# Both signs on the activations, the convolution by token halves, and softplus operands in PSUM, in an eight-core hybrid megakernel

## The chip, the cores and the metric

The kernel runs on all 8 cores of one Trainium2 chip, one program on every core. Two cores share one of the four sequences: both compute all of it except the last layer, of which each computes its own tokens. There is no exchange between cores. The metric is the device time in microseconds of the slowest core.

## The reference

Eight residual blocks on x of 4 x 512 tokens x 256 channels, each behind a layer norm: state-space, FFN, attention ("local"), the same FFN, latent attention, a modulated MLP, shared-key attention, the modulated MLP. The change touches the first block and the FFN. Cut to them:

```python
# state-space block, INNER = 512 channels in 8 heads of 64
projected = einsum('bld,cd->blc', hidden_states, in_proj_w)
conv_out = silu(b + sum_k w[:, k] * shifted(projected, k))   # 4 causal taps
gate = sigmoid(einsum('bld,cd->blc', hidden_states, gate_proj_w))
X = conv_out.reshape(batch, seqlen, NHEADS, HEADDIM)
dt = softplus(einsum('blhp,hp->blh', X, dt_w) + dt_b)
a = exp(dt[..., None] * A)
u = dt[..., None] * B * X
s = _diag_ssm_scan(a, u)                # s_t = a_t * s_(t-1) + u_t
y = C * s + D * X
out = einsum('blc,dc->bld', y.reshape(batch, seqlen, INNER) * gate, out_proj_w)

# FFN (twice, with the same weights), HIDDEN = 256, INTER = 1024
x = fwht(x * SU_ug) / SCALE             # Walsh-Hadamard over 256
x_up = x @ W_up.T * (Wscale_ug[:INTER] * SCALE)
x_gate = x @ W_gate.T * (Wscale_ug[INTER:] * SCALE)
x = silu(x_gate) * x_up
x = fwht(x * SU_dp) / SCALE             # over 1024
x = x @ W_down.T * (Wscale_dp * SCALE)
```

## The kernel before

All engines walk one list of stages, `PLAN` (`make_plan`, L229), and each emits its own part of a stage in that order; semaphores carry the dependencies. Each engine runs its own queue strictly in order, so the order of the stages, and that of the calls inside one stage, decides what waits behind what. Tokens are worked in two halves of 256 (s = 0, 1), channels on the partitions where a product needs it. Three single PSUM banks (`row`, a ring whose owners `make_ring` fixes), two double ones (`score`) and `pv` hold all products.

**Start.** x is normalized by halves (`var`, `norm`; GpSimd makes the reciprocal root by `pow`), turned to channels on TensorE (`nT_`, L708), and copied from PSUM to `nT` by ScalarE (L1461).

**State-space stage** (`ssm`, one function on each engine). TensorE projects both halves of the four blocks of 128 channels into four banks (`conv_banks`, L701). For each block ScalarE makes the fourth tap with the bias (`tap`, L1585, 512 wide, into `exact`), VectorE adds three shifted taps (L1398), each behind the one before, ScalarE applies Silu (L1590) and the skip D*X (`skip`, L1594). TensorE sums the eight heads' dt (L1036) between the four gate products. VectorE and ScalarE make softplus on 8 partitions (L1404 to L1422, L1627 to L1632), with operands in the SBUF tiles `soft` and `soft2`. TensorE spreads dt over the channels (`to_heads`, L1062), ScalarE makes the decay exp(dt*A) (`decays_of`, L1608), VectorE makes u, scans, and combines with skip and gate (L1427, L1429, L1432, L1434), a chain of four for each block; TensorE projects each block into `score0` (`to_out`, L1071). The trace calls the large tiles of this stage `stacks`.

**Folds.** The Hadamard transform of 256 is two stages: over 128 partitions by a product with `had`, and a butterfly over the two channel blocks. Both are folded into the up and gate weights: `fold_wide` (L983) makes, for each of eight pieces of 512 columns, a product of two pairs, with `had` or `had_minus`, and ScalarE writes it to `wide` with the sign vector as scale (L1574). The folds alternate between `row0` and `pv`. Two are issued ahead of `to_heads(0)`, four among the blocks, two behind. The down weights have three butterflies on GpSimd (`combine`, under `prepare`, L1677) and a product `fold_down` (L997), scaled by VectorE (L1373).

**Behind the stage.** VectorE adds the output (L1131), normalizes both halves (L1154), and drains the down-folds; TensorE turns half 0 (L708), ScalarE copies it, and `hid` (L701 up, L961 gate) follows eight times, with tanh (L1558) and gating (L1341, L1345). When the last two folds are issued and drained, GpSimd begins to clear tiles (L1677 MEMSET).

## Time and profile before

| | us |
|---|---|
| median of 3 runs (748.07 to 749.91) | 748.37 |
| the profiled execution, its own time | 749.79 |
| its span, first to last instruction, slowest core (core 3) | 748.0 |
| TensorE busy | 639.4 |
| VectorE busy | 403.7 |
| ScalarE busy | 282.3 |
| GpSimd busy | 140.6 |
| spans of the eight cores | 741.6 to 748.0 |
| granted TensorE clock, mean of core 3, as a share of full | 0.883 |

Times of rows are microseconds from the start of the span. In a timeline row the first number is the start, the second the time from the first start to the last end of the instructions merged in it, x4 their count, and in brackets stands how long the engine idled before and what ended that. An fp32 product shows as two passes, so x4 is a product of two pairs. PEld is the load of weights. The granted clock is 1.00 at 2.4 GHz and 0.50 at 1.2 GHz.

### The profile page before, as it was taken

How to read it: one execution, taken by the hardware profiler on the slowest of the kernel's cores; microseconds unless marked ns; L12 is line 12 of the kernel's file. 1: busy time of each engine (PE TensorE's matmuls, PEld its weight loads, DVE VectorE, ACT ScalarE, POOL GpSimd, SP SyncE). 2: the span in 40 equal slices, each digit the busy share in tenths (PEclk: the TensorE clock that was granted, in tenths of full speed). 3: DMA queues.
4: the chain of work that ended last, by engine and by line, in shares of the span. 5: the costliest groups of instructions: out<-in, count | busy, mean ns of one | idle time of the engine just before them, and what ended most of it. 6: DMA issues, size and time to landing. Idle time of an engine off the chain costs nothing.

```text
span 748.0 us, 10710 instructions; the slowest of 8 cores (741.6 to 748.0 us)
## 1 busy us (share of the span) xinstructions
PE 639.4 (85%) x4010; PEld 379.8 (51%) x4010; DVE 403.7 (54%) x845; ACT 282.3 (38%) x457; POOL 140.6 (19%) x233
## 2 busy tenths in 40 slices
PE   7999986769999999769988779998975999844988
PEld 5346865324444478633444448644863244431567
DVE  2675435659888443448872622481324787444412
ACT  2732121136677831212766132045200277520620
POOL 3605011212461101021130311020001112140100
PEclk9989987669999999955999779979986599976999
DMA  8840005420100000642117005000404000234000
GB/s 242 215 129 1 0 13 63 59 27 2 61 4 2 3 0 1 77 70 25 58 32 86 1 2 71 14 3 5 61 0 62 3 2 2 34 50 45 3 1 14
DMA packets 27635, 28.83 MB, mean 39 GB/s; under 512 B 8264, under 2 KB 24136, under 8 KB 26944
## 3 DMA queue, kind: packets, MB, share of 16 engines
q1 hardware_dynamic: 26512, 25.66, 19.5%
q0 software_dynamic: 1072, 2.49, 2.1%
q8 instruction: 32, 0.52, 0.3%
q14 instruction: 19, 0.16, 0.1%
HBM read 13.64 MB, written 0.26 MB: 19 GB/s over the span
## 4 chain that ended last, share of the span: by engine, by line
PE 69%; DVE 16%; DMA 5%; ACT 4%; issue 3%; SPq 1%; POOL 1%; DVEq 0%; ACTq 0%
PE pv L901 10%; PE score L877 10%; PE row L701 9%; PE row L826 8%; PE score L701 8%; PE score L961 6%; DVE peaks L1284 6%; PE row L979 6%; DMA stacks<-part 2%; PE row L708 2%; DMA stacks<-peak_part 2%; PE row L912 2%; PE score L966 1%; DVE exact L1398 1%; SPq L682 1%
## 5 line engine op out<-in xcount | busy, mean ns | idle before, releaser
L1284 DVE TENSOR_REDUCE peaks<-row 128x1 f32<-128x512 f32 (+3 forms) x352 | 199.2, 616 | 54.8 <-PE row L826 32.5
L1525 ACT ACTIVATE probs<-score 128x1024 f32<-128x1024 f32 (+1 forms) x168 | 165.1, 984 | 88.9 <-PE score L877 62.9
L826 PE MATMUL row<-stacks 96*128 96x512 bf16 (+3 forms) x352 | 123.1, 416 | 31.0 <-DMA stacks<-part 21.6
L877 PE MATMUL score<-stacks 99*128 99x256 bf16 (+1 forms) x672 | 110.4, 280 | 10.0 <-DMA stacks<-peak_part 9.5
L901 PE MATMUL pv<-probs,values 128*17 128x256 f32 (+1 forms) x1344 | 103.5, 381 | 6.0 <-ACT oT L1546 4.1
L877 PEld LDWEIGHTS score<-stacks 99*128 99x128 bf16 x672 | 59.8, 101 | 64.8 <-issue 46.4
L826 PEld LDWEIGHTS row<-stacks 96*128 96x128 bf16 x352 | 36.3, 105 | 71.7 <-DVE peaks L1284 39.6
L701 PE MATMUL score<-nT,wide 128*128 128x256 f32 x240 | 60.8, 400 | 4.6 <-DVE exact L1189 3.0
L1677 POOL TENSOR_TENSOR peak_rest<-peak_rest,peak_part 8x128 f32<-8x128 f32 x44 | 18.4, 418 | 244.9 <-ACT peak_rest L1538 244.8
L1341 DVE SCALAR_TENSOR_TENSOR silu_g<-silu_g,score 128x512 f32<-128x512 f32 x28 | 19.2, 687 | 74.9 <-ACT silu_g L1562 37.5
L701 PEld LDWEIGHTS score<-nT,wide 128*128 128x128 f32 x240 | 47.2, 201 | 14.6 <-issue 8.1
L901 PEld LDWEIGHTS pv<-probs,values 128*17 128x17 f32 x1344 | 22.4, 95 | 63.2 <-issue 38.5
L1677 POOL TENSOR_TENSOR rstd<-veps,minus_half 128x2 f32<-128x2 f32 x16 | 11.3, 706 | 223.6 <-DVE veps L1139 223.6
L979 PE MATMUL row<-wide,stacks 128*128 128x256 f32 x224 | 49.6, 380 | 0.8 <-DVE rest L1215 0.8
L1537 ACT ACTIVATE peak_part<-row 8x128 bf16<-8x128 f32 x44 | 11.7, 265 | 96.0 <-PE row L858 96.0
L1308 DVE RECIPROCAL recip<-row 128x8 f32<-128x8 f32 x44 | 9.0, 204 | 71.8 <-PE row L912 71.8
L961 PE MATMUL score<-nT,wide 128*128 128x256 f32 x192 | 46.7, 379 | 0.0
L979 PEld LDWEIGHTS row<-wide,stacks 128*128 128x128 f32 x224 | 42.4, 190 | 6.8 <-DVE rest L1215 1.2
L961 PEld LDWEIGHTS score<-nT,wide 128*128 128x128 f32 x192 | 36.5, 190 | 5.0
L1558 ACT ACTIVATE silu_g<-score,ff_scale 128x256 f32<-128x256 f32 x32 | 13.4, 471 | 62.2 <-PE score L961 62.2
L708 PE MATMUL row<-ident,nrm 128*128 128x128 f32 x64 | 12.8, 334 | 25.8 <-DVE nrm L1154 18.7
L701 PE MATMUL row<-nT,small 128*128 128x256 f32 (+1 forms) x96 | 32.6, 501 | 1.4 <-ACT nT L1461 1.4
(186 smaller groups left out, 770.6 us busy)
## 6 DMA issues: line engine op xcount, KB each, us to landing
stacks<-part SPq DMA_DIRECT2D x81, 128.0 KB
stacks<-peak_part SPq DMA_DIRECT2D x132, 2.0 KB
stacks<-in_ff_ug SPq DMA_DIRECT2D x1, 2048.0 KB, 15.7
stacks<-part POOLq DMA_DIRECT2D x15, 128.0 KB, 4.7
stacks<-in_ff_down SPq DMA_DIRECT2D x1, 1024.0 KB, 9.9
wide<-in_mod_in SPq DMA_DIRECT2D x1, 1024.0 KB, 8.7
wide<-in_mod_up SPq DMA_DIRECT2D x1, 1024.0 KB, 11.5
wide<-in_mod_down SPq DMA_DIRECT2D x1, 1024.0 KB, 13.9
```

The costliest lines, as they stand in the source:

```text
L701: last = nc.tensor.matmul(dst, w, v, start=i == 0, stop=i == len(pairs) - 1)
L708: last = nc.tensor.transpose(by_half(b)[:, c, t * P:t * P + P], src[:, t0 + t, c * P:c * P + P], ident[:, :])
L826: last = nc.tensor.matmul(b.t[:, 0:keys - k0], queries(l, s, g)[0:STACK, h, t * P:t * P + P], keys_of(l)[0:STACK, head_of_keys(kind, h), k ...
L877: last = nc.tensor.matmul(bt[:, c, q0:], keys_of(l)[0:STACK + 3, head_of_keys(kind, h), kt * P:kt * P + P], queries(l, s, g)[0:STACK + 3, ...
L901: last = nc.tensor.matmul(b.t[32 * c:32 * c + VW, q0:H], values_at(l)[:, kt, hk, :], probs[:, n % 2, c, q0:], start=kt == 0, stop=kt == la ...
L912: last = nc.tensor.transpose(b.t[:, t * P:t * P + P], oT[:, q % 2, t * P:t * P + P], ident[:, :])
L961: last = nc.tensor.matmul(b.t[:, 0, ts], gate_w[i][:, k, o], src[:, k, cols], start=k == 0, stop=kind != "modulated" and k == DK - 1)
L979: last = nc.tensor.matmul(by_half(b)[:, t, :], hidden[s][:, j, t * P:t * P + P], down_w[i][:, j, :], start=j == 0, stop=j == FJ - 1)
L1284: ins = nc.vector.tensor_reduce(peaks[:, m // 4 % 2, h % 4, t:t + 1], b.t[:, 0:keys], AX.X, ALU.max, negate=True)
L1341: link(nc.vector.scalar_tensor_tensor(gate, gate, 1.0, b.t[:, 0, :], ALU.add, ALU.mult))
L1525: nc.scalar.activation(probs[:, n % 2, :, q0:], b.t[:, :, :].rearrange("p a (b t) -> p (a b) t", b=2)[:, :, q0:], ACT.Exp, scale=(8.0 if M ...
L1677: op(*args, **more).then_inc(*sig.next(key))
```

## The change

Three parts.

**Both signs on the activations.** A product with `had` is now made of each weight piece alone (`fold_wide`: one matmul instead of two), and ScalarE only copies it. The butterfly over the two channel blocks and the signs go onto the turned activations of both FFNs: ScalarE writes block 0 times its sign into `nT` (`turned_out`), and VectorE makes difference and sum with block 1 (`both_signs`); `hid` waits for VectorE instead of ScalarE. `folds` is put in another order, so that `hid` waits only for the folds of its columns, four of which are now issued behind the output products.

**Convolution by halves.** A new stage `conv` stands behind each half's `nT`. Half 0 goes to the two `score` banks, half 1 (with three tokens of the other) to the single ones and `pv`; taps are 256 wide, and Silu works in place.

**Softplus in PSUM.** The exponential e lies in `row1` and the logarithm in `pv`. On ScalarE `gates(0)` and `skip(2)` move from ahead of the last Silu to behind the softplus, and the preparation of the signs on VectorE moves behind dt.

The core of the diff:

```diff
-    plan += [("nT", 0, s) for s in range(HALVES)] + [("ssm", 0)]
+    plan += [(name, 0, s) for s in range(HALVES) for name in ("nT", "conv")] + [("ssm", 0)]
...
-        conv_banks = [(b, b.t[:, :]) for b in single] + [(score[1], score[1].t[:, 1, :])]
+        soft_e, soft_ln = single[1].t[0:SSM_HEADS, :], pv.t[0:SSM_HEADS, :]
+        def conv_bank(s, c):
+            if s == 0:
+                return score[c // 2], score[c // 2].t[:, c % 2, 0:H]
+            b = [*single, pv][c]
+            return b, b.t[:, 0:H + TAPS - 1]
...
-        folds = [(w, k, n) for w in range(2) for k in range(DK) for n in range(2)]
+        folds = [(w, k, n) for n in range(2) for w in range(2) for k in range(DK)]
...
# TensorE
-                            for u in range(len(folds) - 2, len(folds)):
-                                pe.wait_ge(*fold_bank(u).act.at(("fold", u)))
-                            pe.wait_ge(*ring("nT", l, s).act.at(("nT", l, s)))
+                            pe.wait_ge(*turned(l, s))
+                    if kind == "ffn":
+                        for u in range(4 * (j // 2) + 2, 4 * (j // 2) + 4):
+                            pe.wait_ge(*fold_bank(u).act.at(("fold", u)))
...
-                    product(b.t[:, :], [(had[:, :], stage_ug[:, w, 0, cols]),
-                                        ((had, had_minus)[k][:, :], stage_ug[:, w, 1, cols])])\
+                    nc.tensor.matmul(b.t[:, :], had[:, :], stage_ug[:, w, k, cols], start=True, stop=True)\
                         .then_inc(*b.fill(("fold", i), "act"))
...
+                def conv(l, s):
+                    if s == 0:
+                        pe.wait_ge(*ssm_w_in.at("all"))
+                    pe.wait_ge(*ring("nT", l, s).act.at(("nT", l, s)))
+                    cols = slice(s * (H - TAPS + 1), T if s else H)
+                    for c in range(CT):
+                        b, dst = conv_bank(s, c)
+                        if s:
+                            b.wait_free(pe)
+                        product(dst, [(ssm_in[:, k, c * P:c * P + P], nT[:, k, cols]) for k in range(DK)])\
+                            .then_inc(*b.fill(("conv", s, c), "dve"))
...
# VectorE
+                def both_signs(l, s):
+                    if MIXED[l] != "ffn":
+                        return
+                    b, a, d = ring("nT", l, s), nT[:, 0, tokens(s)], nT[:, 1, tokens(s)]
+                    dve.wait_ge(*signed.at((l, s)))
+                    link(nc.vector.scalar_tensor_tensor(d, by_half(b)[:, 1, :], ff_minus[:, :], a, ALU.mult, ALU.add))
+                    nc.vector.scalar_tensor_tensor(a, by_half(b)[:, 1, :], ff_sign[:, 1:2], a, ALU.mult, ALU.add)\
+                        .then_inc(*b.dve.next(("nT", l, s)))
...
-                    z, r, e, u = soft[:, 0, :], soft[:, 1, :], soft2[:, 0, :], soft2[:, 1, :]
+                    z, r, e, u = soft[:, 0, :], soft[:, 1, :], soft_e, soft2[:, 1, :]
...
-                    nc.vector.tensor_tensor(dt8, r, z, ALU.add).then_inc(*dt_ready.next(l))
+                    nc.vector.tensor_tensor(dt8, soft_ln, r, ALU.add).then_inc(*dt_ready.next(l))
...
# ScalarE
+                def tap(s, c):
+                    b, v = conv_bank(s, c)
+                    act.wait_ge(*b.filled.at(("conv", s, c)))
+                    nc.scalar.activation(sx[:, c, tokens(s)], v[:, s * (TAPS - 1):], ACT.Identity, bias=ssm_vec[:, 0, c:c + 1],
+                                         scale=conv_w[:, c, TAPS - 1:TAPS]).then_inc(*conv_tap.next((s, c)))
...
+                def turned_out(l, s):
+                    b = ring("nT", l, s)
+                    if MIXED[l] != "ffn":
+                        evacuate(b, ("nT", l, s), nT[:, :, tokens(s)])
+                        return
+                    act.wait_ge(*b.filled.at(("nT", l, s)))
+                    act.wait_ge(*ssm_dve.at("signs"))
+                    nc.scalar.activation(nT[:, 0, tokens(s)], by_half(b)[:, 0, :], ACT.Identity, scale=ff_sign[:, 0:1])\
+                        .then_inc(*signed.next((l, s)))
```

How it moves the instructions at two places. The first is TensorE from the last dt products (L1036) to the second output product. Before, L701 with `row` or `pv` is a fold, L1062 the broadcast of dt, L1071 the output product:

```order
12 L1036 MATMUL row<-stacks,dt_w 8x512 x2
13 L701 MATMUL score<-nT,small 128x512 x2
14 L701 MATMUL row<-stacks 128x512 x2
15 L701 MATMUL pv<-stacks 128x512 x2
16 L1062 MATMUL row<-oT,part 128x512 x2
17 L701 MATMUL row<-stacks 128x512 x2
18 L701 MATMUL pv<-stacks 128x512 x2
19 L1062 MATMUL row<-oT,part 128x512
20 L1071 MATMUL score<-small,stacks 128x256 x4
```

In the changed kernel the fold is L999, the broadcast L1069, the output product L1078, the down-fold L1007:

```order
10 L1069 MATMUL row<-oT,part 128x512 x2
11 L999 MATMUL row<-stacks 128x512
12 L1069 MATMUL row<-oT,part 128x512
13 L999 MATMUL pv<-stacks 128x512
14 L1069 MATMUL row<-oT,part 128x512
15 L1078 MATMUL score<-small,stacks 128x256 x4
16 L999 MATMUL row<-stacks 128x512
17 L1078 MATMUL score<-small,stacks 128x256 x4
18 L999 MATMUL pv<-stacks 128x512
19 L1078 MATMUL score<-small,stacks 128x256 x8
```

No fold stands ahead of the first broadcast any more, and one matmul instead of two or four ahead of the others; four folds stand behind the output products, where two pairs did.

The second place is VectorE behind the state-space stage, up to the gating of the first FFN product. Before:

```order
59 L1154 TENSOR_SCALAR nrm<-x,mv,rstd 128x256 x4
60 L1373 SCALAR_TENSOR_TENSOR wide<-row,ff_sign,stacks 128x256 x4
61 L1341 SCALAR_TENSOR_TENSOR silu_g<-silu_g,score 128x512
62 L1345 SCALAR_TENSOR_TENSOR stacks<-score,ff_scale,silu_g 128x256 x2
63 L1373 SCALAR_TENSOR_TENSOR wide<-row,ff_sign,stacks 128x256 x2
```

In the changed kernel (L1163 normalizes, L1392 drains the down-folds, L1189 and L1190 are the two signs, L1360 gates):

```order
61 L1163 TENSOR_SCALAR nrm<-x,mv,rstd 128x256 x4
62 L1392 SCALAR_TENSOR_TENSOR wide<-row,ff_sign,stacks 128x256 x4
63 L1189 SCALAR_TENSOR_TENSOR nT<-row,ff_minus,nT 128x256
64 L1190 SCALAR_TENSOR_TENSOR nT<-row,ff_sign,nT 128x256
65 L1360 SCALAR_TENSOR_TENSOR silu_g<-silu_g,score 128x512
```

The two instructions that the first FFN product waits for stand behind both halves' normalization and four drains of down-folds.

## Rows read from the trace of the kernel before

**Rows 1.** The page: granted clock in 40 slices of the span, and the chain by engine

```profile
PEclk9989987669999999955999779979986599976999
...
PE 69%; DVE 16%; DMA 5%; ACT 4%; issue 3%; SPq 1%; POOL 1%; DVEq 0%; ACTq 0%
```

**Rows 2.** DMA issues (last number: us to landing), and timeline of the convolution

```profile
small<-in_ssm_in SPq DMA_DIRECT2D x1, 512.0 KB, 7.5
...
2.12 0.43 SPq L1783 DMA_DIRECT2D small<-in_ssm_in  x1
...
17.86 6.76 DVE L1398 SCALAR_TENSOR_TENSOR exact<-row,conv_w,exact 128x511 f32<-128x511 f32 x9 [7.33 <-ACT exact L1585]
...
26.88 0.63 ACT L1590 ACTIVATE stacks<-exact 128x512 f32<-128x512 f32 x1
```

**Rows 3.** Timeline of the softplus

```profile
25.87 5.43 POOL L1677 TENSOR_TENSOR wide<-stacks 128x512 f32<-128x512 f32 x4
...
29.06 0.89 DVE L1404 TENSOR_SCALAR decay<-decay 128x4 f32<-128x4 f32 x1 [2.21 <-ACT decay L1624]
...
29.87 0.73 DVE L1410 TENSOR_SCALAR hT<-row,dt_b 8x512 f32<-8x512 f32 x1
...
32.08 1.28 ACT L1629 ACT_TABLE_LOAD   x1
32.10 0.42 DVE L1417 TENSOR_SCALAR heads_out<-heads_out 8x512 f32<-8x512 f32 x1 [0.51 <-ACT heads_out L1627]
...
34.35 0.68 DVE L1422 TENSOR_TENSOR oT<-hT 8x512 f32<-8x512 f32 x1 [0.41 <-ACT hT L1632]
...
36.45 0.69 ACT L1608 ACTIVATE stacks<-row,decay 128x512 f32<-128x512 f32 x1 [0.69 <-PE row L1062]
```

**Rows 4.** Waits from 0 to 66 us (total, times, longest), timeline of the blocks

```profile
ACT stacks L1608 <- PE row L1062: 9.6, 4, 5.9
...
37.25 0.75 DVE L1427 SCALAR_TENSOR_TENSOR stacks<-row,ssm_vec,stacks 128x512 f32<-128x512 f32 x1 [2.22 <-ACT stacks L1608]
...
47.38 0.75 DVE L1427 SCALAR_TENSOR_TENSOR stacks<-row,ssm_vec,stacks 128x512 f32<-128x512 f32 x1 [3.05 <-ACT stacks L1608]
...
54.92 0.69 DVE L1434 SCALAR_TENSOR_TENSOR stacks<-stacks 128x512 f32<-128x512 f32 x1
...
57.59 0.69 DVE L1131 TENSOR_TENSOR x<-x,score 128x512 f32<-128x512 f32 x1 [1.57 <-PE score L1071]
```

**Rows 5.** Timeline behind the stage, up to the first FFN product

```profile
59.90 1.88 PE L701 MATMUL pv<-stacks 128*128 128x512 f32 x4
...
61.61 1.88 PE L997 MATMUL row<-wide,stacks 128*128 128x512 f32 x4
...
62.32 2.25 DVE L1154 TENSOR_SCALAR nrm<-x,mv,rstd 128x256 f32<-128x256 f32 x2 [0.26 <-POOL rstd L1677]
62.43 0.95 POOL L1677 MEMSET small<- 128x1024 f32 x1
...
64.49 1.77 DVE L1373 SCALAR_TENSOR_TENSOR wide<-row,ff_sign,stacks 128x256 f32<-128x256 f32 x4
...
64.82 1.96 PE L701 MATMUL score<-nT,wide 128*128 128x256 f32 x8 [0.89 <-ACT nT L1461]
```

**Rows 6.** Windows: from:to, us, busy (x count) of PE, PEld, DVE, ACT, POOL; granted clock, DMA share, GB/s

```profile
37.30:39.20 1.90, 0.00 (x0) 0.00 (x0) 1.86 (x2) 1.89 (x4) 0.00 (x0) 0.58 1.03 336
39.20:44.40 5.20, 5.17 (x6) 2.18 (x7) 4.93 (x7) 1.47 (x2) 0.00 (x0) 0.50 0.98 307
...
98.80:101.80 3.00, 0.39 (x3) 0.03 (x1) 2.08 (x9) 0.84 (x2) 0.79 (x2) 1.00 0.00 0
102.50:109.30 6.80, 6.19 (x14) 4.23 (x15) 1.08 (x3) 1.41 (x3) 1.01 (x1) 0.50 0.07 17
```

**Rows 7.** Timeline, layer 3: the turn of half 1, and its first product

```profile
277.69 0.63 PE L708 MATMUL row<-ident,nrm 128*128 128x128 f32 x4
...
281.61 1.89 PE L701 MATMUL score<-nT,wide 128*128 128x256 f32 x8
```

139 lines of the change are left out of this document (66 added, 73 removed).

## The prediction

> **What bounds the kernel now.** I read the page's chain first: TensorE carries 69% of it, VectorE 16% [rows 1]. So a microsecond counts only where TensorE runs or waits for something on that chain, and I followed the timeline of the slowest core where the change works, from 7 to 102 us. Four things are to be seen there.
>
> - Convolution: VectorE works twelve 512-wide taps without a gap from 17.86 us (nine of them in 6.76); the last one releases ScalarE's last Silu at 26.88, which ends at 27.51 [rows 2].
> - Softplus: a serial chain through VectorE and ScalarE ends with dt at 35.03 (34.35 + 0.68); the first decay factor starts at 36.45 [rows 3].
> - Four channel blocks: each takes VectorE some 3.56 us (37.25 to 40.81), but blocks three and four start late, because ScalarE's decays wait 9.6 us in all for TensorE's broadcast L1062, which is queued behind weight folds, and VectorE waits for the decays: block three starts at 47.38, 3.05 us late [rows 4]. Block four is a further 1.15 us late (47.38 + 3.56 = 50.94 against 55.61 - 3.52 = 52.09) and ends at 54.92 + 0.69 = 55.61; the output half arrives for the addition at 57.59 [rows 4].
> - Tail: TensorE finishes the last folds and the first two down-folds (starts at 59.90 and 61.61, 1.71 us for four passes, so 0.43 a pass), turns the rows and starts the first FFN product at 64.82 [rows 5]. From there it is busy without a break to 98.8, so the start of that product is the number that counts.
>
> **The change, part by part.** The sum is made on the slowest core of one execution, which took 749.79 us with a span of 748.0; the median shown, 748.37, is 1.4 lower, and the difference is applied to it.
>
> 1. Convolution by halves. The first half's products can start when the projection weights have landed, at 2.12 + 7.5 = 9.6 us [rows 2], instead of after both halves have been turned. Eight 256-wide products at the half clock that the same place has now (0.43 a pass, two passes each) end near 15; VectorE can start near 11.7. It then has 24 taps of 256 instead of 12 of 512. A 512 tap costs 6.76 / 9 = 0.75; the nearest 256-wide rows are 1.77 / 4 = 0.44 each, back to back [rows 5]. Since each tap waits for the one before, I take 0.49, with bounds of 0.44 and, with 0.1 for each release, 0.55. 24 x 0.49 = 11.8 against 9.0 us, plus 0.3 of gaps: end at 23.8 to 24.3 instead of 26.86. ScalarE, whose taps are doubled too, has its last Silu done near 25.4. Gain 2.1 us; bounds 1.2 (taps of 0.55) and 2.6 (taps of 0.44, where ScalarE's own queue of eight taps, a table load and two skips ends it).
>
> 2. Softplus. The small negation L1404 lasts 0.89 us here for 4 columns and ends at 29.95; GpSimd's butterfly steps, 1.36 us each from 25.87, end at 27.2, 28.6 and 29.9 [rows 3]. I read it as held by the step that runs; GpSimd's steps do not move, so an earlier negation gets through near 27.2. Then r and z (0.66 + 0.68), the exponential 0.72, a table load 1.28, a dummy, Ln 0.63, the last addition 0.68: dt near 32.4 instead of 35.03. Three instructions change memory. Reading PSUM, an 8x512 instruction takes 0.73 (L1410); the same form between SBUF tiles took 0.42 (L1417) [rows 3]. So u = e + 1 costs 0.3 more, which lies under the 1.28 us table load: nothing. The page "VectorE: DVE Perf Modes", section "Why PSUM operands drop a tier", of the Trainium skill says that an fp32 operand in PSUM takes away the double rate, which speaks against this part; the trace agrees with 0.73 against 0.42. "ScalarE: Activation LUTs", section "Step-by-step", says that ScalarE writes PSUM faster than SBUF; no row of this profile has such a pair.
>    Then ScalarE is the bound, not dt: it now does the table load for tanh, the gates of two blocks (1.0) and a skip (0.71) ahead of the first decay. Ln ends at 31.6; + 1.3 + 0.2 + 1.0 + 0.7 puts the first decay at 34.9 instead of 36.45 and block one at 35.6 instead of 37.25: gain 1.65, less than the 2.6 of dt.
>
> 3. Blocks. TensorE issues the broadcasts ahead of single folds, so blocks run back to back: 35.6 + 4 x 3.56 = 49.8 instead of 55.61. Gain 5.8 in all, of which 4.2 is waits.
>
> 4. TensorE's granted clock. Between the gates and the first output product TensorE has now only two 0.86 us folds and four broadcasts (8 rows of weights) in some 9 us. Now, a stretch with one fold and two such broadcasts is followed by clock 0.50 from about 37.6 to 44.4 [rows 6]. I expect the half level from about 35 until TensorE has been steadily busy for some microseconds, 45 to 48.5. At that level an output product takes 3.4 us instead of 1.7. The queue of to_out 0 (from 41.7), fold, to_out 1, fold, to_out 2 then ends near 51, not 49.8, and the addition comes at 52.2 (bounds 51.0 with a full clock, 53.0). Gain at this point 5.4 of 57.59.
>
> 5. The fold's halving. Eight products go from 1.72 to 0.86 us: 6.9 us of TensorE. Only four of them now stand behind the output products. From the addition (A), TensorE would be through the folds, two down-folds and the turn at A + 6.35. But the product no longer waits for a copy on ScalarE. VectorE must add both signs, and in its queue that stands behind the second half's normalization and four down-fold instructions. From rows: first half normalized A + 4.7; second A + 4.75 to A + 7.1, because its two instructions take 2.25 us instead of 0.73 while GpSimd's memset runs [rows 5] (same order, so the same collision); four down-folds 1.77: A + 8.9; two sign instructions of 256, 0.48 each and some 0.1 of releases: first product at A + 9.95. Now it is at A + 7.23. Loss 2.7. So the first product comes at 62.15, 2.7 us earlier than now.
>
> 6. That leaves TensorE idle for 3.6 us (A + 6.35 to A + 9.95) ahead of its longest dense stretch. Idle for 3.0 us (98.8 to 101.8) is followed by 6.8 us at clock 0.50 [rows 6]. Half level costs half of the time that it covers of busy work: 3.4 us gives 1.7, 6 us gives 3.0. I take 2.1; bounds 0 and 3.1.
>
> 7. The other FFN. In layer 3 the second half is turned at 277.69, during which one hidden product is still ahead; the product that needs it starts at 281.61 [rows 7]. The copy now is done at 279.2. With VectorE behind tanh and its own 1.57 us of gating, the signs are done near 281.3: just hidden, 0 to 0.3. In layer 3's first half VectorE gets 0.95 us amid the attention row maxima: 0.1 to 0.5. Together 0.4. In layer 1 the second half has ten microseconds to spare: nothing.
>
> Sum: -5.4 + 2.7 + 2.1 + 0.4 = -0.2, so 748.2.
>
> **Rivals.** A measurement of this kernel can tell about 0.3% (2.2 us) from no change.
>
> *A, the forecast:* the stage gains 5 us and the hand-over to VectorE with the clock behind it takes them back: 748.2. For it: the 2.25 us collision and the half clock after a 3 us idle stand in the profile. Against: the clock's moment is not certain. Chance 0.50.
>
> *B, gain kept:* the level stays full before the first FFN product, or the collision with the memset does not come. Without 2.1 of clock and with A at 51.4: -6.2 + 2.7 + 0.4 = -3.1, 745.3; with a shorter VectorE queue as well, 744.5. For it: the work taken off TensorE is real and the page's clock line reads 9 in the slice behind an idle of 0.89 us in the same place [rows 1, 5]. Against: the idle is four times as long. Chance 0.29.
>
> *C, slower:* the half level outlasts the block stage, because the new order spreads TensorE's work so thin between 31 and 50 us. If it lasts past 50 us instead of 48.5, to_out 2 and 3 run at half as well: the addition comes at 54.7, the first product at 64.65 (-0.2), then 2.1 to 3.1 and 0.4: 750.7 to 751.7. It decides from the point where the level is still 0.5 when block three is ready at 46.3 and does not rise by 50. For it: half levels of over 20 us do occur later in this kernel, where the page's clock line reads 5 for two slices of 18.7 us [rows 1]. Against: between 39.2 and 44.4 continuous work brought it back [rows 6]. Chance 0.21, with small mishaps of the same sign.
>
> The change also might not do what it says: only 4 of the 8 halved folds lie where TensorE is the bound, so "one product per weight" could be worth nothing; that is in A.
>
> **How the numbers follow.** The likeliest case gives 748.2. Low end 744.7: A at 51.0, no clock loss. High end 751.0: into C. By the page's first line the spans run from 741.6 to 748.0 us with the same code (I take it: the half levels fall differently on each); a shift of some microseconds can redraw that by one or two, and the range takes it in. A's own range is 746.2 to 750.3. Faster 0.30, same 0.50, slower 0.20.
>
> **What would show it.** Right, step by step: last Silu done near 25.4; block one at 35.6 with ScalarE, not TensorE, before it; no wait of VectorE for decays in blocks three and four; clock 0.5 from about 35 to 45 or more; addition near 52; second normalization again over 2 us; a TensorE idle of over 3 us ahead of the first FFN product, ended by VectorE's L1190, and clock 0.5 behind it. Wrong: first product before 60 us, or full clock behind it (then B); half clock beyond 50 us (then C); or waits for L1189 in attention of more than 1 us.

## The result: 1.3% slower, by a clock level that the trace of before does not have

The changed kernel took 758.76 us in the median of four executions (754.91, 762.38, 755.14, 771.13), the kernel before 748.22 on the same chip. The ratio is 1.0126, 95% interval [1.0091, 1.016]. It is formed over executions in which the two dies agree (where these are too few it stands as "none formed" below); medians and the counts of cores take all. The profiled execution took 754.91 us.

The list of cores, span and mean granted clock, is where to start:

```profile
core 0: 750.5 us, clock 0.861
core 1: 753.1 us, clock 0.859
core 2: 744.4 us, clock 0.882
core 3: 741.5 us, clock 0.885
core 4: 742.1 us, clock 0.887
core 5: 743.2 us, clock 0.882
core 6: 744.0 us, clock 0.882
core 7: 742.7 us, clock 0.883
```

Six cores are somewhat faster than those of the kernel before (741.6 to 748.0 us), two are 7 to 10 us slower than the rest's 743. The same windows on cores 1 and 2 (columns as in [rows 6]) show what sets them apart:

```profile
core 1 of [0, 1, 2, 3, 4, 5, 6, 7], span 753.1 us
...
8.00:12.00 4.00, 3.53 (x16) 3.10 (x17) 2.53 (x7) 1.69 (x3) 0.65 (x1) 1.00 1.01 303
14.00:30.00 16.00, 16.00 (x38) 6.98 (x37) 12.12 (x27) 12.37 (x19) 13.07 (x11) 0.81 0.86 232
...
46.00:60.00 14.00, 13.55 (x40) 8.08 (x38) 8.14 (x24) 3.39 (x6) 4.34 (x5) 0.81 0.00 0
...
176.00:190.00 14.00, 13.22 (x118) 5.65 (x118) 13.79 (x28) 10.19 (x16) 2.25 (x7) 1.00 0.01 2
```

```profile
core 2 of [0, 1, 2, 3, 4, 5, 6, 7], span 744.4 us
...
14.00:30.00 16.00, 13.73 (x37) 5.39 (x35) 12.19 (x23) 11.78 (x18) 14.84 (x12) 1.00 0.91 241
...
176.00:190.00 14.00, 12.20 (x103) 5.87 (x104) 12.51 (x25) 7.43 (x10) 4.68 (x6) 1.00 0.12 39
```

From 12.5 us core 1's TensorE is granted 0.81 of its speed wherever core 2's is granted 1.00, half-speed stretches apart, and full speed again only at 172 us. Core 0 does the same from 12.3 us; cores 2 to 7 never do. The cost, read at one line, the third L1377 addition to the residual (core 3 first, then core 1):

```profile
288.76 0.69 DVE L1377 TENSOR_TENSOR x<-x,row 128x512 f32<-128x512 f32 x1 [4.43 <-PE row L990]
```

```profile
298.11 0.69 DVE L1377 TENSOR_TENSOR x<-x,row 128x512 f32<-128x512 f32 x1 [4.43 <-PE row L990]
```

Core 1 is 9.4 us late there, although at the first addition (L1140) it was 1.7 us ahead of core 3 (51.78 against 53.52).

**The prediction's steps on core 3**, which answers to [rows 2 to 5]. Timeline of the changed kernel:

```profile
24.72 0.62 ACT L1619 ACTIVATE stacks<-stacks 128x512 f32<-128x512 f32 x1
...
31.96 0.68 DVE L1442 TENSOR_TENSOR oT<-pv,hT 8x512 f32<-8x512 f32 x1
...
35.59 0.75 DVE L1452 SCALAR_TENSOR_TENSOR stacks<-row,ssm_vec,stacks 128x512 f32<-128x512 f32 x1 [2.18 <-ACT stacks L1637]
...
46.26 0.75 DVE L1452 SCALAR_TENSOR_TENSOR stacks<-row,ssm_vec,stacks 128x512 f32<-128x512 f32 x1
...
49.09 0.69 DVE L1459 SCALAR_TENSOR_TENSOR stacks<-stacks 128x512 f32<-128x512 f32 x1
...
53.52 0.69 DVE L1140 TENSOR_TENSOR x<-x,score 128x512 f32<-128x512 f32 x1 [3.33 <-PE score L1078]
...
58.26 2.25 DVE L1163 TENSOR_SCALAR nrm<-x,mv,rstd 128x256 f32<-128x256 f32 x2 [0.26 <-POOL rstd L1715]
58.37 0.95 POOL L1715 MEMSET small<- 128x1024 f32 x1
...
60.42 1.77 DVE L1392 SCALAR_TENSOR_TENSOR wide<-row,ff_sign,stacks 128x256 f32<-128x256 f32 x4
62.23 0.48 DVE L1189 SCALAR_TENSOR_TENSOR nT<-row,ff_minus,nT 128x256 f32<-128x256 f32 x1
62.75 0.48 DVE L1190 SCALAR_TENSOR_TENSOR nT<-row,ff_sign,nT 128x256 f32<-128x256 f32 x1
...
63.28 1.99 PE L711 MATMUL score<-nT,wide 128*128 128x256 f32 x8 [3.32 <-DVE nT L1190]
```

The last Silu ends at 25.34 (forecast 25.4, before 27.51), dt at 32.64 (32.4), block one starts at 35.59 (35.6) and the four follow without a wait to 49.78 (49.8). The addition comes at 53.52, 0.5 us outside its bounds (52.2, at most 53.0): VectorE waits 3.33 us for the output products, although the half-speed stretch ends at 48.1, inside the forecast of 45 to 48.5. The first FFN product comes 9.76 us behind it (9.95): the 2.25 us beside the memset came back, and TensorE waited 3.32 us for L1190 (3.6).

And the clock, first on core 3, then on core 4:

```profile
34.60:48.00 13.40, 13.40 (x19) 5.55 (x19) 11.96 (x14) 5.54 (x9) 0.00 (x0) 0.50 0.76 250
63.30:98.00 34.70, 34.38 (x160) 29.30 (x160) 14.32 (x33) 5.68 (x14) 3.69 (x3) 1.00 0.00 1
```

```profile
34.60:44.60 10.00, 9.73 (x14) 3.90 (x14) 9.41 (x11) 4.69 (x8) 0.00 (x0) 0.50 0.87 286
46.00:60.00 14.00, 11.75 (x43) 7.23 (x41) 11.45 (x26) 4.06 (x7) 5.17 (x6) 1.00 0.00 0
62.00:65.00 3.00, 3.00 (x9) 2.37 (x8) 0.00 (x0) 0.00 (x0) 2.78 (x3) 0.50 0.00 0
66.00:98.00 32.00, 31.15 (x147) 26.44 (x145) 14.78 (x36) 6.21 (x15) 0.00 (x0) 1.00 0.00 1
```

On core 4 both half-speed stretches are where steps 4 and 6 put them; on core 3, whose rows the sum was made from, the second one does not come. So the question is the 0.81 level: what brings it, and is it the change's doing?

### The profile page after: what moved, and what is told of

Read it like the earlier page. It is cut to its first block, busy times and chain, and to the rows that moved or that the text cites. A ratio compares the mean times of both kernels' runs of the same rounds, so it can differ in the third digit from the quotient of the medians.

```text
span 753.1 us, 10721 instructions; the slowest of 8 cores (741.5 to 753.1 us)
## 1 busy us (share of the span) xinstructions
PE 650.8 (86%) x3994; PEld 387.8 (52%) x3994; DVE 409.3 (54%) x865; ACT 282.3 (37%) x461; POOL 140.6 (19%) x233
## 4 chain that ended last, share of the span: by engine, by line
PE 71%; DVE 14%; DMA 5%; ACT 4%; issue 3%; SPq 2%; POOL 1%; DVEq 0%; ACTq 0%
PE pv L911 10%; PE score L711 10%; PE score L887 9%; PE row L836 9%; PE row L711 8%; PE score L972 6%; PE row L990 6%; DVE peaks L1303 6%; DMA stacks<-part 2%; DMA stacks<-peak_part 2%; PE row L718 2%; PE row L922 2%; PE score L977 1%; PE score L1078 1%; SPq L692 1%
## 5 line engine op out<-in xcount | busy, mean ns | idle before, releaser
L887 PE MATMUL score<-stacks 99*128 99x256 bf16 (+1 forms) x672 | 108.2, 276 | 9.7 <-DMA stacks<-peak_part 9.2
L711 PE MATMUL score<-nT,wide 128*128 128x256 f32 x240 | 64.5, 418 | 5.4 <-DVE exact L1208 3.0
L1360 DVE SCALAR_TENSOR_TENSOR silu_g<-silu_g,score 128x512 f32<-128x512 f32 x28 | 19.3, 688 | 83.3 <-ACT silu_g L1583 45.8
L711 PEld LDWEIGHTS score<-nT,wide 128*128 128x128 f32 x240 | 49.5, 211 | 16.6 <-issue 7.2
L990 PE MATMUL row<-wide,stacks 128*128 128x256 f32 x224 | 52.7, 396 | 0.8 <-DVE rest L1234 0.8
L972 PE MATMUL score<-nT,wide 128*128 128x256 f32 x192 | 50.6, 403 | 0.0
L990 PEld LDWEIGHTS row<-wide,stacks 128*128 128x128 f32 x224 | 44.5, 199 | 7.7 <-DVE rest L1234 1.2
L972 PEld LDWEIGHTS score<-nT,wide 128*128 128x128 f32 x192 | 39.3, 204 | 6.3
L711 PE MATMUL row<-nT,small 128*128 128x256 f32 (+2 forms) x84 | 29.5, 513 | 2.1 <-ACT nT L1486 2.1
L718 PE MATMUL row<-ident,nrm 128*128 128x128 f32 x64 | 11.9, 318 | 21.1 <-DVE nrm L1163 14.0
```

Of the source, the lines that this page charges most:

```text
L711: last = nc.tensor.matmul(dst, w, v, start=i == 0, stop=i == len(pairs) - 1)
L718: last = nc.tensor.transpose(by_half(b)[:, c, t * P:t * P + P], src[:, t0 + t, c * P:c * P + P], ident[:, :])
L887: last = nc.tensor.matmul(bt[:, c, q0:], keys_of(l)[0:STACK + 3, head_of_keys(kind, h), kt * P:kt * P + P], queries(l, s, g)[0:STACK + 3, ...
L972: last = nc.tensor.matmul(b.t[:, 0, ts], gate_w[i][:, k, o], src[:, k, cols], start=k == 0, stop=kind != "modulated" and k == DK - 1)
L990: last = nc.tensor.matmul(by_half(b)[:, t, :], hidden[s][:, j, t * P:t * P + P], down_w[i][:, j, :], start=j == 0, stop=j == FJ - 1)
L1360: link(nc.vector.scalar_tensor_tensor(gate, gate, 1.0, b.t[:, 0, :], ALU.add, ALU.mult))
```

## The experiments

Eighteen runs on five chips, called 1 to 5 here (that of the result above is not among the numbers); every chip also ran the kernel before. Two counts are used. A pair of cores (0 and 1, 2 and 3, 4 and 5, 6 and 7) is "at 0.81" in an execution if the mean granted clock of the two is under 0.871. That is a proxy: it misses a pair that enters late (one of *again2* at 662 us, mean 0.872). The onset is the time of a profile at which a core's clock first becomes 0.81; in every profile the two cores of a pair entered within 0.3 us of each other. In what was expected of the runs, "middle level" is 0.81, and the names of the theories (start, density, fold, order, step) say which part of the schedule is held to bring it.

### Chip 1: does it come back, and is it the start?

*again* is the changed kernel.

> The changed kernel itself, unaltered. In its first profile cores 0 and 1 had a granted clock of 0.81, a level between half and full, from 12 to 172 us, and ended 7 to 10 us later than cores 2 to 7, which were about 3 us faster than the cores of the kernel before. Start theory (the convolution's products now begin early enough that the engine's clock has not yet fallen to half, so several cores of a die load TensorE at full clock at 9 to 13 us, and the middle level follows): it comes back in nearly every execution, at least two cores with a mean clock below 0.868, 752 to 772 us. Chance theory (it belongs to that chip or moment): 744 to 747 us, no core with a mean clock below 0.875.

*late*, the products of half 0 behind both turns.

> The changed kernel, but TensorE computes both token halves' convolution products behind the second turn, as before, so that it stands idle for longer ahead of them and begins them at half clock; the rest of the change stays. Start theory: no core reaches the middle level, mean clocks 0.88 to 0.89, and the kernel takes 744 to 747 us (the 3 us that the undisturbed cores gained, less up to 1 us of the earlier start). Density theory (the middle level comes from the state-space stage as a whole, which now has less idle time on TensorE from 20 to 60 us): the products' start makes no difference, at least two cores below 0.868 and 752 us or more.

```diff
 def conv(l, s):
+    if s == 0: return
+    for h in range(HALVES): half(l, h)   # the body of conv, for one half
```

*before_warm*, added to the kernel before:

```diff
+if l == 0 and s == 0:            # behind the first turn
+    for _ in range(3):
+        nc.tensor.matmul(score[0].t[:, 0, :], rest[:, 0, 0:P], rest[:, 0, :], start=True, stop=True)
```

> The kernel before, with three more 128x512 matmuls of zeros behind the first turn, whose results nothing reads: they are extra work. They fill TensorE's idle time at 8 to 11 us, so that the unchanged convolution products begin at full clock. Start theory: the middle level appears in the kernel before too, at least two cores below 0.868 and 752 us or more. Density theory: no middle level; the products take 16 x 0.2 us less, 745 to 748 us. If neither, the products' early start is harmless by itself.

*noconv*, the convolution functions, their banks and the plan line as before.

> The changed kernel with the convolution as before (products, taps and Silu over all 512 tokens, in one stretch behind both turns); single Hadamard products, the butterfly on the activations, the three dt products back to back and softplus in PSUM stay. Start theory: no middle level, 745 to 748 us, about 2 us behind an undisturbed core of the changed kernel, since the last Silu goes back from about 25.4 to 27.5. Density theory: the folds' part carries the middle level, two or more cores below 0.868 and 752 us or more.

| chip 1 | median us | ratio [95%] | pairs at 0.81 |
|---|---|---|---|
| before | 749.38 | | 9 of 92 |
| again | 758.34 | 1.013 [1.0102, 1.0158] | 11 of 20 |
| late | 757.89 | 1.0088 [1.0056, 1.012] | 14 of 52 |
| before_warm | 749.06 | 0.9992 [0.9972, 1.0012] | 6 of 48 |
| noconv | 762.47 | none formed | 11 of 24 |

What the level costs shows within one kernel and one chip. The median of the executions with at least one pair at it, and of those with none:

| chip 1 | with a pair at 0.81 | with none |
|---|---|---|
| before | 762.9 us (7 of 23) | 749.0 us (16 of 23) |
| late | 759.3 us (9 of 13) | 752.7 us (4 of 13) |
| changed kernel | 758.3 us (5 of 5) | |

The level comes back with the change and is not a matter of the moment; but the kernel before has it too, in 9 of 92 pairs, and only its first profile happened to hold none. The start theory as I put it falls twice: full clock ahead of the products does nothing in *before_warm*, and *noconv* has the level without early products. *late* halves the share of pairs, but with four pairs on a chip 9 of its 13 executions still have one, and its ratio is still 1.0088. So neither the start nor the folds carry it alone.

### Chip 2: the other parts

*nofold*: two products per fold against had and had_minus, signs in the copy, none on VectorE, in the change's places.

> The changed kernel with the Hadamard products as before: two products per fold against the plus and the minus matrix, signs in the fold's copy on ScalarE, no sign operations on VectorE; they stay at the places in the order that the change gave them. Of 9 executions of the changed kernel so far every one had a pair of neighbouring cores at the middle clock level (19 of 36 pairs), of 23 of the kernel before 7 had one (9 of 92 pairs), and the kernel before with early products 6 of 48. Fold theory (the single products and the butterfly bring it): under 15 in 100 pairs, median 746 to 750 us. Order theory (it is brought by the three gate products standing together behind dt, or by the shorter stage): 35 or more in 100 pairs, median 755 us or more.

*gates_apart*:

> The changed kernel with TensorE's gate products where they were, between the dt products (gate, dt, gate, dt, gate, dt, dt, gate), so that its queue has shorter waits from 19 to 28 us. Order theory: under 15 in 100 pairs of cores at the middle level, median 746 to 750 us. Fold theory: 35 or more in 100, median 755 us or more.

```diff
-to_dt(1) to_dt(2) to_dt(3) gate(1) gate(2) gate(3)
+gate(1) to_dt(1) gate(2) to_dt(2) to_dt(3) gate(3)
```

The minus line is the changed kernel's order on TensorE, the plus line that of the kernel before: this move belongs to the change too, beside the three parts named above.

*before_gates*, the reverse edit in the kernel before, with ScalarE's gates(0) and skip(2) moved behind the softplus chain.

> The kernel before with one thing of the change: TensorE computes three of the four gate products together behind the dt products, and ScalarE evacuates the first two and the third skip term behind the softplus chain. Order theory: 35 or more in 100 pairs of cores at the middle level, median above 753 us. Fold theory: about 10 in 100 pairs, as before; the undisturbed cores within 1 us of the 744.2 of the kernel before.

*conv_only*, the convolution by halves in the kernel before.

> The kernel before with the convolution by token halves alone: early products of half 0, taps in place in sx, Silu of a block once both halves are done. My prediction's step has the last Silu 2.1 us earlier and nothing lost: undisturbed cores about 742 us on average against 744.2, pairs of cores at the middle level about 10 in 100. Start theory in its weaker form (the earlier start of the products adds to what brings the middle level): 25 or more in 100 pairs.

| chip 2 | median us | ratio [95%] | pairs at 0.81 |
|---|---|---|---|
| before | 765.64 | | 111 of 128 |
| nofold | 764.69 | 0.9994 [0.996, 1.0027] | 43 of 52 |
| gates_apart | 768.03 | 1.0028 [0.9999, 1.0057] | 34 of 48 |
| before_gates | 770.22 | 1.0072 [1.003, 1.0113] | 36 of 36 |
| conv_only | 766.17 | 1.0019 [0.9987, 1.0051] | 43 of 48 |

Neither the fold nor the order theory can be judged here: on this chip the kernel before is at 0.81 nearly always and takes 16 us more than on chip 1. The chip matters more than any part. The profiles are worth more than the counts, below.

### Chip 3: is the cost fixed, and where does the kernel before enter the level?

*again2* is the changed kernel.

> The changed kernel once more, on whichever chip this lands. Two chips have differed: on the first the kernel before had 9 of 92 pairs of cores at the middle clock level and the changed one 19 of 36, on the second the kernel before already had 111 of 128. Threshold theory (the change only brings the chip nearer to what makes the middle level, so it costs most where the kernel before stays just under it): here the two kernels differ by the pairs that the change adds, about 1.3% on a chip where the kernel before shows under 2 in 10, within 0.5% where it shows 8 in 10 or more. Fixed-cost theory (the change costs 10 us wherever it runs): 1.2 to 1.6% on any chip.

*before_again* is the kernel before.

> The kernel before, for its onsets: 747 to 750 us on a chip like the first, 762 to 768 us on one like the second. In all profiles so far a pair of cores entered the middle level at about 13, 20, 31 to 35, 110 or 735 us and left it some 160 us later. Start theory: here no pair enters at 13 us, because TensorE's clock falls to half ahead of the convolution's products on at least one core of each pair. Density theory: onsets at 13 us too.

*fold_only*, the changed kernel with the convolution and TensorE's order of gate and dt products as before. It keeps more than the single folds: also the places of folds and broadcasts in TensorE's queue, ScalarE's order and softplus in PSUM.

> The changed kernel with the convolution and the order of the gate products as before: the single Hadamard products, the signs on the activations and softplus in PSUM remain. If the single products and their surroundings bring the middle level, pairs at it are at least twice those of the kernel before (where that has under 4 in 10); if the grouped gates and the early products bring it, as many as the kernel before. By the steps of my prediction undisturbed cores stand at 744 to 747 us, since a gain of 2 to 4 us at the residual addition is given back ahead of the first FFN product.

*fill60*, in the changed kernel ahead of the first FFN product:

> The changed kernel with three extra 128x512 products of the rest buffer, which nothing reads, in TensorE's idle time ahead of the first FFN product (60.0 to 63.3 us on core 3). Step 6 of my prediction: without the idle time the clock doesn't fall to half at 60 to 67 us, and the cores that had that window (4 and 6 in the first profile) are 1.5 to 3 us shorter, undisturbed cores 742 to 743 us on average against 744. Rival: the window there costs nothing, or comes later all the same: 744 us. Pairs at the middle level as in the changed kernel.

```diff
+if kind == "ffn" and s == 0 and j == 0:
+    score[HIDS[l, s, j] % 2].wait_free(pe)
+    for _ in range(3):
+        nc.tensor.matmul(score[HIDS[l, s, j] % 2].t[:, 0, :], rest[:, 0, 0:P], rest[:, 0, :], start=True, stop=True)
```

| chip 3 | median us | ratio [95%] | pairs at 0.81 |
|---|---|---|---|
| before | 762.28 | | 72 of 116 |
| again2 | 762.44 | 1.0017 [0.9962, 1.0073] | 25 of 48 |
| before_again | 762.99 | none formed | 17 of 28 |
| fold_only | 764.59 | 1.0005 [0.9973, 1.0037] | 26 of 48 |
| fill60 | 761.54 | 0.9995 [0.9955, 1.0035] | 32 of 56 |

The cost is not fixed: here the two kernels are level, because the kernel before is at 0.81 as often. It enters the level elsewhere, at 20 to 21 us in two pairs and at 112 to 113 us in two. Core 4 of *before_again*, ahead of its onset at 112.7 us and behind it:

```profile
109.00:112.00 3.00, 3.00 (x17) 2.67 (x15) 0.69 (x1) 0.63 (x3) 0.00 (x0) 1.00 0.24 55
114.00:123.00 9.00, 7.24 (x28) 5.76 (x26) 8.17 (x19) 0.63 (x1) 0.00 (x0) 0.81 0.60 66
```

The fixed-cost theory falls. *fold_only* has 26 of 48 pairs, not above the kernel before (72 of 116), but its test was to count only where the kernel before has under 4 in 10, and here it has 6 in 10: it decides nothing on the folds.

### Chip 4: onsets again, and a candidate

*again3* is the changed kernel.

> The changed kernel again, for the onsets of the middle clock level. In seven profiles with the early products, 8 of the 11 pairs whose two cores both kept full clock at 7 to 12 us entered it at 12 to 15 us, and none of the 17 other pairs; in seven profiles without them none of 28 pairs did before 18 us. Start theory: the same here, onsets before 16 us only in pairs that both kept full clock. Rival (chance): onsets before 16 us in other pairs too. Threshold theory for the ratio: over 1% slower only if the kernel before shows the level in fewer than 3 of 10 pairs here.

*late_fill* is *late* with the products of *fill60*.

> Candidate: the changed kernel with both halves' convolution products behind the second turn (no early load) and three extra products of the rest buffer in TensorE's idle time ahead of the first FFN product. Start theory: no onset before 16 us, so fewer pairs at the middle level than again3, and undisturbed cores at 741 to 743 us. If onsets at 18 to 21, 31 to 35 and 106 to 113 us take their place, the pairs are as many as in again3 and the median differs by under 0.4%.

*noconv2* is *noconv* again, *before_warm2* is *before_warm*.

> The changed kernel with the convolution as before, again, for its onsets. Start theory: none before 16 us. Density theory: onsets at 18 to 36 us in more pairs than in the kernel before (2 of 4 pairs in its profile on the third chip), because the gate products stand together from 24 to 30 us at full clock.

> The kernel before with three extra products of zeros behind the first turn, on another chip. Full clock alone, with no early load of real data, should give no onset before 16 us even though all pairs keep full clock; if full clock is what matters, onsets at 13 to 16 us appear in most pairs. Median within 0.4% of the kernel before either way.

| chip 4 | median us | ratio [95%] | pairs at 0.81 |
|---|---|---|---|
| before | 758.23 | | 29 of 140 |
| again3 | 758.57 | 1.0092 [1.0041, 1.0143] | 27 of 48 |
| late_fill | 760.54 | 1.0077 [1.0, 1.0153] | 14 of 48 |
| noconv2 | 761.12 | 1.0053 [0.9986, 1.012] | 14 of 48 |
| before_warm2 | 757.87 | 0.9986 [0.9915, 1.0056] | 12 of 52 |

Here the change costs again. The kernel before has a pair at 0.81 in 21 of 35 executions (median 761.1 us, the other 14 at 748.9), the changed kernel in 12 of 12. In *again3* all four pairs had kept full clock and all entered at 13 us. Core 4:

```profile
9.00:12.80 3.80, 3.80 (x20) 3.13 (x18) 2.98 (x8) 2.09 (x4) 0.00 (x0) 1.00 0.99 299
14.00:30.00 16.00, 16.00 (x39) 7.12 (x38) 12.15 (x25) 11.79 (x18) 14.89 (x12) 0.81 0.92 249
176.00:190.00 14.00, 13.78 (x124) 6.02 (x121) 13.83 (x29) 10.11 (x16) 2.23 (x6) 1.00 0.01 2
```

*noconv2* missed its expectation: two pairs entered at 14 and 15 us without early products. They too had kept full clock on both cores; core 2:

```profile
10.50:14.00 3.50, 3.50 (x18) 2.93 (x17) 0.00 (x0) 0.60 (x1) 0.00 (x0) 1.00 1.02 304
15.50:30.00 14.50, 12.55 (x29) 4.76 (x28) 10.71 (x15) 10.02 (x15) 13.64 (x12) 0.81 0.85 235
```

*late_fill* is no improvement: one pair came in at 21 us instead, and the six cores without the level ended at 746.2 on average, against 743.8 for the eight of *late*, although they were 2.2 us ahead at 118 us. Behind that point they spend 156.5 us at half speed, those of *late* 153.4, which explains up to some 1.5 us of the loss (an estimate: half of the difference); the rest is open.

### Chip 5: full clock, or the step out of idle time?

*early_warm*, the changed kernel with two such products of zeros behind the first turn.

> The changed kernel with two extra 128x512 products of zeros, which nothing reads, behind the first turn, in TensorE's 0.8 to 1.5 us of idle time ahead of the convolution's products. In the profiles so far, a pair that kept full clock and went from such idle time into dense products was at the middle level 4 to 5 us later in 14 of 18 cases (again3, again2, conv_only, noconv2 and others), but in none of 8 where zero products filled the idle time (before_warm, before_warm2), although all of those kept full clock. Step theory (what matters is going from idle to dense products at full clock, on both cores of a pair): no onset before 18 us although nearly all pairs keep full clock, fewer pairs at the middle level than the changed kernel's 5 to 6 in 10, and a median below 757 us where the kernel before stands at 749 to 758. Start theory as it stood (early products of real data at full clock are enough): onsets at 12 to 15 us in most pairs, more than in the changed kernel since all pairs keep full clock.

*early_warm_fill*, both additions.

> Candidate: the same, with three extra products of the rest buffer in the idle time ahead of the first FFN product as well. Step theory: neither an onset before 18 us nor a half-clock stretch at 60 to 67 us; undisturbed cores at 741 to 743 us, and on a chip where the kernel before is mostly undisturbed a median 2 to 4 us below it. Start theory as it stood: onsets at 12 to 15 us in most pairs, median 757 us or more.

Before: 766.69 us, 84 of 92 pairs. *early_warm* took 762.66, ratio 0.9957 [0.9924, 0.999], with 42 of 48 pairs; *early_warm_fill* 763.05, 0.9971 [0.9935, 1.0006], 47 of 48. Core 0 and core 6 of *early_warm*, at 14 to 30 us:

```profile
14.00:30.00 16.00, 16.00 (x39) 7.03 (x39) 12.22 (x24) 10.99 (x17) 14.13 (x11) 0.82 0.90 250
```

```profile
14.00:30.00 16.00, 14.28 (x39) 5.85 (x38) 12.15 (x24) 11.47 (x18) 14.60 (x12) 1.00 0.89 242
```

The step theory falls: all eight pairs of the two profiles kept full clock with the idle time filled, and seven entered at 14 us. That both are nonetheless not slower than the kernel before has a likely reason in the third L1377 addition (L1358 in the kernel before); on chip 5 itself the kernel before was not profiled. In the changed kernel it stands at 288.9 us on 14 cores without an earlier onset and at 298.6 on 16 cores that entered at 12 to 15 us: 9.7 us lost. (The remaining pair of its four profiles, one of *again*, entered at 30.6 us and is 13.1 us late.) In the kernel before it stands at 290.6 on 8 cores without, 303.0 on 4 that entered at 20 to 21 us, 304.8 on 4 that entered at 112 to 113: 12.4 and 14.2 us lost. The level lasts 158 to 166 us wherever it ends within the run (12.3 to 171.8, 20.1 to 180.0, 35.0 to 196.1, 112.7 to 274), except 175 to 177 us on six cores of *before_gates*. That an early entry costs less fits with what it covers: by 118 us the changed kernel's cores have been at half speed for 19.2 us, those of the kernel before for 14.9.

### The onsets of all twenty profiles together

| | pairs | onset at 12 to 15 us |
|---|---|---|
| early products, both cores at full clock from 7 to 12 us | 23 | 19 |
| early products, one or both at half | 17 | 0 |
| no early products, both at full clock | 11 | 2 |
| no early products, one or both at half | 29 | 0 |

This is what the change does to the level, as far as the profiles show. The early products start at 8.0 to 10.1 us, the products of the other kernels at 9.5 to 11.9. Leaving aside the pairs that were given products of zeros, neither core's clock has then fallen in 15 of 32 pairs, and 12 of these enter the level at 12 to 15 us; without early products it has not fallen in 3 of 32, and these enter too, at 14, 15 and 18 us. The products of zeros keep the clock up on all 16 pairs that have them: with early products behind them 7 of 8 enter, without 0 of 8. *conv_only* isolates the part: the kernel before with nothing but the convolution by halves has three pairs with onsets at 14 us.

In the two profiles of the kernel before, the idle time until 10 to 11 us comes with a clock that falls on one core of each pair at least, and the onsets there are at 20, 112 and 735 us. The kernel before was profiled on chip 3 and on the chip of the result alone, so where its pairs enter on chips 2 and 5, which have the level nearly always, is not shown. In the changed kernel the level is at 8 of 16, 11 of 20, 25 of 48 and 27 of 48 pairs on the four chips that ran it.

### What each part is worth without the level

The first residual addition, the mean over the cores of all profiles that were not at 0.81 before 60 us (standard error 0.3 to 0.7):

| kernel | cores | us |
|---|---|---|
| before (and before_again) | 12 | 56.6 |
| conv_only | 2 | 56.8 |
| fold_only | 4 | 55.7 |
| gates_apart | 6 | 55.2 |
| noconv | 12 | 53.8 |
| late | 8 | 52.8 |
| nofold | 8 | 52.2 |
| changed kernel | 14 | 51.4 |

Put back one at a time, the order of the gate products is the largest part, 3.8 us (*gates_apart*), the convolution 2.4 (*noconv*), the single folds 0.8 (*nofold*, not clear of its error of 0.8). These sum to more than the 5.2 gained, because the parts need each other. The convolution alone gives nothing (*conv_only*), and the order of the gates alone costs: on the six cores of *before_gates* that entered the level at 20 to 21 us the addition comes at 62.6 to 66.0, on the four of *before_again* that entered there at 60.3 to 61.0. Core 6 of *before_gates*, then core 0 of *before_again*:

```profile
33.84 0.68 DVE L1422 TENSOR_TENSOR oT<-hT 8x512 f32<-8x512 f32 x1 [0.41 <-ACT hT L1630]
...
39.13 2.38 PE L1062 MATMUL row<-oT,part 8*128 8x512 f32 x4
```

```profile
33.82 0.68 DVE L1422 TENSOR_TENSOR oT<-hT 8x512 f32<-8x512 f32 x1 [0.41 <-ACT hT L1632]
...
35.75 2.38 PE L1062 MATMUL row<-oT,part 8*128 8x512 f32 x4
```

Its dt is no earlier, and the gate products now stand, with the folds, between dt and the broadcast, which starts 3.4 us later.

On core 6 of *conv_only* the softplus starts hardly earlier than in [rows 3] (29.68 against 29.87), since the dt products stand behind gate products on TensorE:

```profile
27.76 1.88 PE L1041 MATMUL row<-stacks,dt_w 128*8 128x512 f32 x4
...
29.68 0.74 DVE L1420 TENSOR_SCALAR hT<-row,dt_b 8x512 f32<-8x512 f32 x1 [0.86 <-PE row L1041]
```

And *gates_apart*, whose dt ends 2.0 us later than on core 4 of the changed kernel (33.93 against 31.91), is where rival C came true: the half level lasts to 50.0 us, and the addition comes at 55.93.

```profile
33.00:49.80 16.80, 15.77 (x21) 6.36 (x22) 13.53 (x20) 8.54 (x13) 0.00 (x0) 0.50 0.49 164
```

## Why the prediction was wrong

**Steps 1 to 3 held** on core 3 to 0.3 us (above). Their split was off: step 1 gave 2.1 us to the convolution, and that gain exists only together with the dt products' move ahead of the gates, which I counted under no step. Of step 2's softplus in PSUM no run takes out the PSUM operands alone; on core 3 the exponential (L1654) and the logarithm (L1659) took 0.68 and 0.59 us, 0.04 less each than before (L1627 0.72, L1632 0.63), and u = e + 1 took 0.68 instead of 0.42, under the table load as forecast.

**Step 4** was right in mechanism; its size was 5.2 us on the mean (56.6 to 51.4) against 5.4, but 4.1 on core 3 (57.59 to 53.52), the core that it was worked out for.

**Step 5** held: 9.8 us from the addition to the first FFN product (51.4 to 61.1) instead of 7.2, forecast 9.95 instead of 7.23. *nofold*, without any sign work on VectorE, is no better (10.5 us), because TensorE then has its double folds to do: either way the hand-over is late.

**Step 6** was oversized, by taking for certain what comes sometimes. The half level fell behind the wait on 6 of 14 cores. From the first product to the first L1377 addition it takes 33.4 us on the other eight, as on all cores before, 35.1 on five and 36.2 on one: 1.7 to 2.8 us where it comes, 0.8 on the mean, not 2.1. *fill60* shows the mechanism: no half level there on any core, 33.4 us on all, and 115.5 us at the end of the layer instead of 118.1 on its four cores without the level. Whether that gain lasts is open: in its profile these four end at 742.7 us, against 744.1 for the changed kernel, but over all executions its cores without the level stand at 744.7 us, those of *again2* at 743.9.

**Step 7** cost nothing, instead of 0.4. In core 3's whole run L1190 keeps TensorE waiting once, at the first FFN product. In layer 3 the second half is turned at 274.28, and the product that [rows 7] show at 281.61 starts at 278.20, 3.92 us behind its turn in both kernels:

```profile
277.37 0.48 DVE L1190 SCALAR_TENSOR_TENSOR nT<-row,ff_sign,nT 128x256 f32<-128x256 f32 x1
...
278.20 1.89 PE L711 MATMUL score<-nT,wide 128*128 128x256 f32 x8
```

**The sum** was -0.2 us. With the sizes as measured it is -5.2 + 2.6 + 0.8 + 0 = -1.8, and that is where the first L1377 addition stands (95.3 against 97.1). At the end of the run cores without the level show 744.1 us (12 cores of the changed kernel's profiles) against 745.7 (8 of the kernel before), with standard errors of 0.8 and 0.9; over all executions 743.4 to 744.5 against 743.1 to 744.6 by chip, no difference that can be told. That the total of case A fits those cores is partly luck: steps 6 and 7 were taken too large, and what was left at 97 us is not seen at the end.

**The step that failed is "how the numbers follow".** I let TensorE have two levels, 0.50 and 1.00, because the profile had two, and closed the range at 751.0 by shifting half-speed stretches. A third level was put at nothing in the sum. The kernel's time is that of its slowest core, and a pair at 0.81 adds some 10 us to that with no step of mine touching it: 9.7 us by the third L1377 addition, and 758.76 us in the median. Rival C had the sign, not the mechanism. The missing rival was in the steps themselves: step 1 starts dense products at 9 us, when the clock may still be full, and asked only what that gains.

The Trainium skill, "TensorE: Matmul & The Clock Gate", section "Seeing it yourself", speaks of a peak-current limiter that takes a whole die to 13/16 of the clock (0.8125, the level seen here) once three of its cores run dense matmuls, and holds it as long as the load lasts. The level agrees. Its extent in the profiles does not: here two cores of a die had it and two had not. In 16 of the 342 executions of the eighteen runs, none of them profiled, all four cores of one die had a mean clock of 0.75 to 0.82 and the kernel took 795 to 831 us, so whole dies may be taken too. And the level was left after some 160 us while the work behind (176 to 190 us, TensorE busy 13.8 of 14 us in *again3*) was as dense as ahead of it. The measurement decides; but the rule would have been a rival with the right sign.

**What stays open.** Why pairs of *before_warm* and *before_warm2* kept full clock (8 of 8) and none entered before 500 us, while seven of eight of *early_warm* and *early_warm_fill* did at 14 us: the runs were on different chips, and the load at 8 to 10 us differs. What sets the chips apart. What brings the later onsets (18 to 21, 31 to 35, 106 to 116, 520 and 660 to 742 us), most of which kernels of either kind have. And why *noconv* and *late* on chip 1 are at 0.81 more often than the kernel before: their profiles there show no onset. No version was found that beats both kernels on every chip: *before_warm* differs from the kernel before by less than can be told, *early_warm* is 0.4% faster on chip 5, the only one that ran it, where the kernel before is nearly always at 0.81.

## What to carry to other kernels

On all cores of a chip, look at the granted clock of every core in several executions before you sum microseconds: one profile can miss a level that costs more than the whole change. When an edit makes TensorE start dense work earlier or closes its idle time, ask for each affected stretch which clock it will have and what the neighbouring core does then, not only how long it is. And compare cores at the same clock: by that the change is worth its 5 us at the first addition and little or nothing at the end, with either number hidden in a median that is 10 us worse. The worth of a part, too, depends on what stands beside it: the order of the gates gains 3.8 us inside the change and costs time alone.

## What the runs showed of the hardware that I had not expected

- A granted clock of 0.81 between half and full, in the profiles always on both cores of a pair, in most cases for 158 to 166 us, then full clock under the same load.
- Chips that run the same kernel at 749.4, 758.2, 762.3, 765.6 and 766.7 us, with 9 of 92, 29 of 140, 72 of 116, 111 of 128 and 84 of 92 pairs at that level.
- Work on TensorE whose results nothing reads kept the clock up (*before_warm*: full clock from 8 to 35 us on all cores) and cost nothing that could be measured.
